# Attention: six heads subtracted on ScalarE behind the first exponential, scores ahead of the last turn, four roundings on GpSimd

## The edit

ScalarE subtracts heads 10 to 15 instead of 12 to 15, and does so between its first exponential of the step and `a_q0_`, instead of behind the second exponential; VectorE's second subtraction shrinks from four heads to two. Heads 10 and 11 wait until VectorE has subtracted heads 8 and 9. On PE the scores of the next block stand ahead of the fourth turn instead of behind it. The rounded rows of blocks 4 to 7 are made by GpSimd (`a_round`, behind `o_round`) instead of ScalarE; the rest of the diff is the semaphores for that.

```diff
+        SUB = 10
+        NSA = NH1 - SUB
...
+            def a_round(b):
+
+                pool.wait_ge(a_z, AZT * (b + 1) - (b + 1 - GT))
+                pool.wait_ge(a_tr, b - 1)
+                nc.gpsimd.tensor_scalar(AT_[:, b % 2, :], AZ[:, b % 2, :], AR[:, b:b + 1], ROUND_H,
+                                        ALU.mult, ALU.add).then_inc(a_zqp, 1)
...
                 if b >= 4:
                     o_round(b - 4)
+                if 3 <= b < NB - 1:
+                    a_round(b + 1)
...
-                for j in range(4):
-                    h = 12 + j
-                    nc.scalar.activation(SS[:, b % 2, h, :], PS[:, 3, P * j:P * j + P], ACT.Identity,
+                for h in (*range(12, NH1), *range(SUB, 12)):
+                    j = h % 4
+                    if h == SUB:
+                        act.wait_ge(a_sub, 2 * b + 2)
+                    nc.scalar.activation(SS[:, b % 2, h, :], PS[:, h // 4, P * j:P * j + P], ACT.Identity,
                                          bias=MX1[:, b % 2, h:h + 1]).then_inc(a_sa, 1)
...
                 if s >= 1:
                     a_exp(s - 1, 0)
+                    a_last_subtract(s)
                 if s + 2 < NB:
                     a_q0_(s + 2)
                 if s >= 1:
                     a_exp(s - 1, 1)
-                if s >= 1:
-                    a_last_subtract(s)
                 if s + 2 < NB:
                     a_q_(s + 2)
...
-                if s + 3 < NB:
-                    a_zq_(s + 3)
+                if s == 0:
+                    a_zq_(GT - 1)
...
-                a, ks = b % 2, slice(8 * c, (8, 12)[c])
+                a, ks = b % 2, slice(8 * c, (8, SUB)[c])
...
-                n = (8, 4)[c]
+                n = (8, SUB - 8)[c]
...
             def a_transpose(b):
-                pe.wait_ge(a_zq, b + 1)
+                if b < GT:
+                    pe.wait_ge(a_zq, b + 1)
+                else:
+                    pe.wait_ge(a_zqp, b - GT + 1)
...
                 pe.wait_ge(a_sub, 2 * b)
-                pe.wait_ge(a_sa, 4 * b)
+                pe.wait_ge(a_sa, NSA * b)
...
                 if k < 3:
                     pe.wait_ge(a_sub, 2 * b + k // 2 + 1)
-                else:
-                    pe.wait_ge(a_sa, 4 * (b + 1))
+                if k >= 2:
+                    pe.wait_ge(a_sa, NSA * b + (NSA, 4)[k - 2])
...
                     a_turn(s - 1, 2)
-                    a_turn(s - 1, 3)
                 if s >= 1 and s + 1 < NB:
                     a_scores(s + 1)
+                if s >= 1:
+                    a_turn(s - 1, 3)
```

More of the change, by code:

```diff
@@ L305, in build @@
         o_qp = sem("o_qp")
+        a_zqp = sem("a_zqp")
         y_d, x3_d = sem("y_d"), sem("x3_d")
@@ L526, in rows @@
                 nc.gpsimd.tensor_scalar(NMR[:, b:b + 1], MV[:, b, 0:1], -1.0, None, ALU.mult).then_inc(a_zp, 1)
-                pool.wait_ge(a_zq, b - 1)
+                if b < GT + 2:
+                    pool.wait_ge(a_zq, b - 1)
+                else:
+                    pool.wait_ge(a_zqp, b - GT - 1)
                 pool.wait_ge(a_zp, 2 * (b - GT) + 1)
@@ L741, in a_zq_ @@
             def a_zq_(b):
-                act.wait_ge(a_z, AZT * (b + 1) - max(0, b + 1 - GT))
+                act.wait_ge(a_z, AZT * (b + 1))
                 if b >= 2:
@@ L1827, in e_hidden @@
                     pe.wait_ge(a_sub, 2 * NB)
-                    pe.wait_ge(a_sa, 4 * NB)
+                    pe.wait_ge(a_sa, NSA * NB)
                 elif n == 0:
```

## The program it belongs to

```python
def _qdq(x):
    s = jnp.maximum(jnp.max(jnp.abs(x), axis=-1, keepdims=True) / 127.0, 1e-08)
    return jnp.clip(jnp.round(x / s), -127.0, 127.0) * s
...
q = _qdq(x) @ _qdq(wq).T + bq
kv = cond @ wkv.T + bkv
k, v = jnp.split(kv, 2, axis=-1)
...
attn = jax.nn.softmax(jnp.einsum('bnhd,bmhd->bhnm', q, k) * scale, axis=-1)
o = jnp.einsum('bhnm,bmhd->bnhd', attn, v).reshape(B, N, C)
out = _qdq(o) @ _qdq(wp).T + bp
```

## Where the time went without the edit

| what | value |
|---|---|
| time, median of 3 runs | 188.21 us (187.48 to 188.28) |
| profiled execution | 187.42 us, its span 185.6 us |
| PE busy | 170.0 us, 92% of the span |
| VectorE (DVE) busy | 151.8 us, 82% |
| ScalarE (ACT) busy | 111.0 us, 60% |
| GpSimd (POOL) busy | 102.4 us, 55% |
| chain that ended last | PE 63%, ACT 15%, DVE 10%, DMA 5%, issue 5% |
| granted clock of TensorE, mean | 0.997 |
| first and last `a_scores` after block 0 start | 91.5 and 131.6 us |

### Profiler output for the unedited kernel

How to read it: one execution, slowest core, us unless ns; L and a number is a source line. 1 busy time by engine, 2 the same in 40 slices (tenths; PEclk the granted TensorE clock), 3 DMA queues, 4 the chain that set the end, 5 groups by cost and what they waited for, 6 DMA issues and landing times.

```text
span 185.6 us, 3751 instructions
## 1 busy us (share of the span) xinstructions
PE 170.0 (92%) x1204; PEld 115.6 (62%) x1204; DVE 151.8 (82%) x459; ACT 111.0 (60%) x281; POOL 102.4 (55%) x177
## 2 busy tenths in 40 slices
PE   7999999998999999989768889989899899999991
PEld 7977666668565555555446575676678557655550
DVE  0789989984589989989998899999984997767654
ACT  2465025733432445764588999997799796553540
POOL 1079999995899531510395238565424569195000
PEclk9999999999999999999999999999999999999998
DMA  5989975200000000000000000000000089955973
GB/s 170 320 253 340 379 321 222 94 0 4 0 2 0 0 2 0 0 4 0 0 0 4 2 0 4 5 0 0 4 0 4 5 164 119 170 108 107 174 184 113
DMA packets 22771, 15.19 MB, mean 82 GB/s; under 512 B 17664, under 2 KB 21344, under 8 KB 22368
## 3 DMA queue, kind: packets, MB, share of 16 engines
q1 hardware_dynamic: 22112, 13.94, 28.3%
q10 hardware_dynamic: 640, 1.02, 1.6%
HBM read 9.68 MB, written 1.07 MB: 58 GB/s over the span
## 4 chain that ended last, share of the span: by engine, by line
PE 63%; ACT 15%; DVE 10%; DMA 5%; issue 5%; SPq 1%; DVEq 0%
PE PS L1835 9%; PE PS L1465 5%; PE PS L1853 5%; PE PS L1461 5%; PE PS L1462 5%; DMA CT<-ctxr 5%; ACT R L772 4%; ACT R L777 4%; PE PS L1566 4%; PE PS L1536 4%; PE PS L1663 4%; PE PS L1500 3%; PE PS L1679 3%; PE PS L1488 3%; PE PS L1649 2%
## 5 line engine op out<-in xcount | busy, mean ns | idle before, releaser
L1147 DVE TENSOR_REDUCE SM<-PS 128x8 f32<-128x1024 f32 x16 | 18.8, 1214 | 1.2 <-PE PS L1649 1.1
L356 POOL TENSOR_TENSOR R<-CT 128x512 f32<-128x512 f32 (+1 forms) x16 | 15.9, 996 | 6.7 <-DMA CT<-ctxr 6.7
L564 POOL TENSOR_SCALAR R<-QT,SM 128x256 bf16<-128x256 f32 x32 | 15.7, 507 | 6.0 <-DVE SM L1226 5.8
L777 ACT ACTIVATE R<-PS 128x512 f32<-128x512 f32 x32 | 18.3, 604 | 0.8 <-PE PS L1663 0.7
L1663 PE MATMUL PS<-CON,R 128*128 128x128 f32 x128 | 18.3, 275 | 0.5 <-ACT R L777 0.5
L1348 DVE TENSOR_TENSOR R<-R,PS 128x512 bf16<-128x512 f32 (+1 forms) x17 | 11.6, 683 | 7.9 <-PE PS L1835 5.9
L502 POOL TENSOR_TENSOR R<-R,ROW 128x256 f32<-128x256 f32 x8 | 5.8, 733 | 21.6 <-ACT R L714 10.9
L573 POOL TENSOR_TENSOR R<-R 128x640 f32<-128x640 f32 (+1 forms) x12 | 15.0, 1280 | 2.8 <-DVE T_R L1072 2.8
L1835 PE MATMUL PS<-R 128*128 128x512 bf16 x64 | 16.4, 379 | 0.0
L911 ACT ACTIVATE R<-PS 128x512 f32<-128x512 f32 x17 | 10.1, 594 | 9.6 <-PE PS L1835 9.5
L1663 PEld LDWEIGHTS PS<-CON,R 128*128 128x128 f32 x128 | 14.3, 140 | 2.1 <-issue 1.7
(11 more groups left out here) (171 smaller groups left out, 444.0 us busy)
## 6 DMA issues: line engine op xcount, KB each, us to landing
WST<-w SPq DMA_DIRECT2D x3, 1024.0 KB, 12.8
T_R<-lagged SPq DMA_DIRECT2D x2, 768.0 KB, 7.7
X<-x SPq DMA_DIRECT2D x2, 512.0 KB, 4.8
CT<-ctxr SPq DMA_DIRECT2D x2, 512.0 KB, 8.2
y<-X SPq DMA_DIRECT2D x8, 128.0 KB, 1.8
WQP<-wqp ACTq DMA_DIRECT2D x1, 512.0 KB, 6.9
WKV<-wkv SPq DMA_DIRECT2D x1, 512.0 KB, 9.9
R<-sw SPq DMA_DIRECT2D x3, 128.0 KB, 4.3
```

What stands on the lines that cost most here:

```text
L356: return eng.tensor_tensor(KV[:, h % RING, lo:hi, 0:32].rearrange("p c (i j) -> p c i j", i=4), k[:, :, 0:4].unsqueeze(3).to_broadcast([P, ...
L564: nc.gpsimd.tensor_scalar(XB[:, u % XS, j, :], MX[:, b, :], GG[:, b, e:e + 1], 1.0, ALU.mult, ALU.mult).then_inc(e_xb, 1)
L777: nc.scalar.activation(ET[:, b % 2, 4 * k:4 * k + 4, :], PS[:, 4 + k % 2, :].rearrange("p (h n) -> p h n", h=4), ACT.Exp).then_inc(a_ex, 1)
L1147: V_.tensor_reduce(MX1[:, b % 2, 8 * c:8 * c + 8], S4[:, 8 * c:8 * c + 8, :], AX.X, ALU.max, negate=True).then_inc(a_mx, 1)
```

## Timing with the edit

Slower: a run takes 4.4% more time than it did.

The changed kernel takes 196.59 us (median of 4 executions, 195.14 to 198.2) against 187.91 us: slower by 8.7 us between the medians, with a ratio of 1.0439, 95% interval 1.0397 to 1.048. The profiled execution took 195.14 us, with a span of 193.3 us instead of 185.6, both at full TensorE clock (mean granted clock 1.000, and 0.997 before). Of the four executions two are at a mean granted clock of 1.000 and 0.995 (195.14 and 195.40 us) and two at 0.979 and 0.971 (197.77 and 198.20 us, the last of which counts as slow and is left out of the ratio); parts of a microsecond are therefore compared by the traces, span against span.

What follows compares the result with a forecast made beforehand. The prediction took a ring through PE, ScalarE and VectorE to bound attention at 6.66 us a block. Its terms summed to 7.7 us, taken as 7 because handoffs overlap, giving 195.2 us, range 192.5 to 197.5.

Steps and rivals of the forecast that it cites:

- ring of waits: Attention: scores, value matmuls, next first turn, `a_zt_`, exponentials with `a_q0_` between, four subtractions, next scores; 6.66 us a block.
- GpSimd is outside the ring: Attention stage: GpSimd is not in the chain that paces the blocks, so moving a rounding there buys little.
- Taking `a_q0_` and an exponential from in front of the subtractions takes 0.93 us off: ScalarE's queue in attention: without these two ahead, the way to the subtractions shortens by 123.10 - 122.17 = 0.93 us.
- Two more subtractions add 0.57: ScalarE in attention: six subtractions instead of four add half of 1.14, 0.57 us.
- The query transpose and the third turn, waiting for `a_q0_`, add 1.33: PE's queue between subtractions and scores: 0.46, 0.07, 0.44 and about 0.5 stand in place of 0.14; 1.33 us added.
- The last turn, its exponential and `o_ev_` behind the scores add 0.8: Ahead of the output projection: 0.5, about 0.55 and 0.40 in series; `o_ev_` ends about 1.5 after scores, not 0.65.
- Together 1.75 a block, 8.4 us: Attention blocks: +0.57 + 1.33 + 0.8 - 0.93, about 1.75 us more, 8.4 instead of 6.66; three blocks pay 4.8 together.
- The two without `o_ev_`: Two attention blocks lacking that copy: about 1.1 us more each.
- the last transition: Last step between attention blocks, without a query transpose: 0.5 us more.
- The last exponential ends about 1.2 us later: End of the attention stage: the last exponential ends about 1.2 us later, given without a working.
- The sum of the terms: Whole attention stage: block costs, first subtraction some 1.0 earlier and later end sum to 7.7 us; 7 taken.
- The way to the other side: VectorE closes the ring: VectorE's maxima and subtractions close it, transpose never late: scores 0.5 us earlier in six blocks, about 185 us; faster 0.04.

## Looking back

### Why the prediction was right, and where its terms were off

The prediction was a slower kernel, 195.2 us (192.5 to 197.5), because one block would need longer for its way round the engines; 196.59 us were measured, and the traces show this mechanism with terms of other sizes.

The main cause: in the attention of the second layer a ring of waits paces the blocks, from one block's scores on PE through the value products, the next transposes and the exponentials back to ScalarE's subtractions and the next scores, and the change put more into that ring in series. One block took 8.05 us instead of 6.66. Two parts of about equal size carry it. The first is ScalarE's order: `a_q0_` (the scaling of the next queries) stands behind the subtractions, PE's in-order queue has the query transpose, which needs it, ahead of the scores, and PE sat idle 7.9 us in five waits there. With `a_q0_` put back ahead of the subtractions alone the kernel took 192.09 us instead of 196.59, its span 190.2 us instead of 193.3. The second is the two extra heads on ScalarE: moved alone into the kernel before, they cost 3.4 us (191.21 against 187.84). With both undone the kernel took 188.47 us, 1.0 us above the kernel before (187.44 beside it); what makes up that 1.0 was not taken apart. The parts add up: 3.1 + 3.4 + 1.0 = 7.5 of the 7.7 us by which the span grew. Moving the rounding to GpSimd alone changed nothing (187.58 against 187.84).

Of the 8.7 us between the medians, the traces account for 193.3 - 185.6 = 7.7. The rest comes from the spread of the executions, above all from two of the four of the changed kernel, 197.77 and 198.20 us; that a lower granted clock (0.979 and 0.971 in the mean) made these longer is likely, and not shown.

Point by point, with what the prediction said in italics (a turn is PE's transposes of four heads, `o_ev_` is ScalarE's copy of an earlier block's transposed outputs out of PSUM):

- *GpSimd is outside the ring.* Right: with the rounding alone moved there the ratio is 0.9992.
- *Taking `a_q0_` and an exponential from in front of the subtractions takes 0.93 us off.* In the ring it was 0.86: the subtractions start right behind the first exponential (126.37 + 0.59 = 126.96 us), 2.58 us behind the start of the output projection (124.38), where it was 3.44 (119.66 to 123.10). The very first group started 0.70 us earlier (95.85 instead of 96.55), not 1.0.
- *Two more subtractions add 0.57.* They took 0.41 to 0.52: six last 1.55 to 1.66 us, four 1.03 to 1.14.
- *The query transpose and the third turn, waiting for `a_q0_`, add 1.33.* The mechanism was right; the size is 0.37 + 0.04 + 0.44 + 0.44 - 0.14 = 1.15. The Trainium skill, "PSUM — Partial Sum Buffer", section "Engine vs sequencer instructions", says that the queues of ScalarE and VectorE are strict first-in-first-out and that matmuls start and complete in program order. The trace agrees: the third turn and the scores start 0.44 and 0.88 us after the late transpose (120.88 us), though the subtractions that the scores wait for had ended at 120.46.
- *The last turn, its exponential and `o_ev_` behind the scores add 0.8.* From the end of the scores to the start of the output projection it is 124.38 - 122.83 = 1.55 us, where 0.79 stood (118.87 to 119.66), so 0.76; the scores themselves issue 0.08 faster.
- *Together 1.75 a block, 8.4 us.* It was 1.39, 8.05 us: as measured the terms above are 0.41 + 1.15 + 0.76 - 0.86 - 0.08, or 1.38. This is the step that missed in size, most of it in the two terms for the subtractions and for the transpose and turn, too large by 0.16 and 0.18. Three blocks paid 0.98, 1.39 and 1.42, 3.8 and not 4.8. The two without `o_ev_` paid 1.22 and 0.97 (predicted 1.1 each), the last transition 0.47 (0.5).
- *The last exponential ends about 1.2 us later.* Another miss, the other way, in a term that was given without a working: the last group of subtractions starts 5.75 us late (141.77 instead of 136.02), and the eight transposes of block 7's turns behind it 7.68 us late (147.57 instead of 139.89), so the end of the stage cost 1.9. Which part it left out can't be said; the traces show where the 1.9 comes from: the last turn of block 6 waits for the second exponential, which ran ahead of the last subtractions and now stands behind them: the turn started 0.23 us after these subtractions (136.25), and now starts 2.29 us after them (144.06). What follows it on PE's queue comes later with it: the router's products of the feed-forward part (0.79 us at 144.69), an earlier block's output and the value products. Rows of the chain of the kernel before, and its turn in the timeline:

```profile
136.02 1.11 ACT R L772 x4
...
139.89 0.99 PE PS L1663 x8
```

```profile
136.25 0.63 PE L1663 MATMUL PS<-CON,R 128*128 128x128 f32 x4 [0.24 <-ACT R L777]
```

Rows of the chain of the changed kernel:

```profile
141.77 1.65 ACT R L789 x6
143.43 0.50 ACT R L794
143.92 0.14 issue
144.06 0.63 PE PS L1682 x4
144.69 0.79 PE PS L1794 x8
...
147.57 0.99 PE PS L1682 x8
```

The sum of the terms, 7.7 us, equals the growth of the span only because the misses cancel: about 1.0 too much in the blocks, 0.7 too little at the end, and 0.3 too much taken off at the start. That the forecast of 195.2 us lies next to the executions at full clock (195.14 and 195.40) is luck as well: 7 was taken instead of 7.7 "as handoffs overlap", for which no row stands, and it was added to a median of 188.21 us, 0.8 above the profiled execution of the kernel before (187.42). The median that was measured is 1.4 higher, 196.59.

- *The way to the other side: VectorE closes the ring.* It did not. VectorE got rid of two heads of eight blocks and its maxima waited longer, 7.7 us in sum instead of 1.2.

### What to carry to other kernels

Work that is brought forward on one in-order queue pushes back what stood there; ask which instruction of another in-order queue waits for the displaced one, and what is queued behind that. Here the subtractions did move up behind the first exponential, but the scores that wait for them stood in PE's queue behind a transpose that waited for the displaced scaling. Give work to the engine with the lower busy share only if it isn't in series there: ScalarE was 60% busy and VectorE 82%, yet two heads moved to ScalarE cost 3.4 us, as ScalarE's subtractions were the ring's last link.

### What the runs showed of the hardware

In some executions TensorE lost half its clock behind a stretch in which PE had little to do. In the profiled execution with only PE's queue put back (fourth turn ahead of the scores, the rest as changed), PE was busy 1.12 of 2 us at 94 to 96 us and 0.36 of 2 at 96 to 98, the longest idle time being 1.69 us; then the granted clock was 0.50, that is 1.2 of 2.4 GHz, for over 5 us. The block in this stretch took 9.98 us from subtractions to subtractions (95.55 to 105.53), a later one 7.65. Stretches of that run (us; then busy time and count of PE, PE weight load, VectorE, ScalarE, GpSimd; granted clock; DMA):

```profile
94.00:96.00 2.00, 1.12 (x8) 0.70 (x8) 2.00 (x2) 1.62 (x6) 2.00 (x4) 1.00 0.00 0
96.00:98.00 2.00, 0.36 (x2) 0.36 (x3) 1.65 (x6) 1.98 (x7) 1.77 (x4) 0.76 0.00 0
98.00:100.00 2.00, 2.00 (x14) 1.67 (x12) 0.16 (x2) 1.67 (x6) 0.48 (x1) 0.50 0.00 0
```

There the scores took 2.02 us in the chain where a later block has 1.07, and the eight transposes of two turns 1.71 instead of 0.87. The profiled execution of the changed kernel with only the two heads back on VectorE shows the same fall (PE busy 1.11 and 1.03 of 2 us in the same two stretches, then 1.94 us for the scores at 98.52). The profiled execution of the changed kernel was as sparse and kept its clock:

```profile
96.00:98.00 2.00, 0.30 (x4) 0.07 (x3) 1.66 (x5) 1.99 (x8) 1.82 (x5) 1.00 0.00 0
```

So a sparse stretch alone does not decide it: the fall came behind two of these three. That it is what took the two longer executions of the changed kernel from 195 to 198 us is likely by their mean clocks, 0.979 and 0.971, but no trace shows those executions.
